# The gate's exponentials behind the gelus of shared chunk 4 instead of chunk 2

### Which function is being tuned?

```python
gate_probs = softmax(x @ gate_w.T)               # 16 experts
top_v, top_i = top_k(gate_probs, 4)
top_v = softmax(top_v)                           # a second softmax over the 4
combine = einsum('tk,tke->te', top_v, one_hot(top_i, 16))
for e in range(16):
    routed += combine[:, e:e+1] * _mlp(x, re_w1[e], re_b1[e], re_w2[e], re_b2[e])
for j in range(2):
    shared += _mlp(x, se_w1[j], se_b1[j], se_w2[j], se_b2[j])
return routed + shared / 2                       # _mlp: gelu(x @ w1 + b1) @ w2 + b2
```

### What was edited?

The call of `gates()` moves, in ScalarE's order, from behind the gelus of chunk 2 to behind those of chunk 4. No other engine's program changes.

```diff
                 after(act, f2_psum, c, 10 ** 6)
                 for n in range(SH * FB if c else 0):
                     gelu(c, n)
-                if c == 2:
+                if c == 4:
                     gates()
```

### Where does the old version spend its time?

How to read it: one execution, slowest core, us unless ns; L and a number is a source line. 1 busy time by engine, 2 the same in 40 slices (tenths; PEclk the granted TensorE clock), 3 DMA queues, 4 the chain that set the end, 5 groups by cost and what they waited for, 6 DMA issues and landing times.

```text
span 697.0 us, 17965 instructions
## 1 busy us (share of the span) xinstructions
PE 619.7 (89%) x4936; PEld 505.5 (73%) x4937; DVE 331.5 (48%) x1195; ACT 414.1 (59%) x1242; POOL 337.7 (48%) x404
## 2 busy tenths in 40 slices
PE   4769989999987898599989999999999999999497
PEld 1446677777774765376689998999999999899232
DVE  1536768888885337510024444444444444444143
ACT  2749999999995443434425555555555555555254
POOL 1069600347777678773014444444444444444354
PEclk9659999999999899699999999999999999999699
DMA  8990000001111112211102222222222222211697
GB/s 171 330 261 3 3 1 3 19 25 50 49 48 47 41 42 70 76 47 42 46 12 59 69 64 62 64 60 64 61 64 61 64 62 62 62 51 35 150 242 190
DMA packets 53721, 51.10 MB, mean 73 GB/s; under 512 B 11136, under 2 KB 43233, under 8 KB 53617
## 3 DMA queue, kind: packets, MB, share of 16 engines
q1 hardware_dynamic: 42874, 33.20, 19.3%
q0 software_dynamic: 10496, 16.95, 8.3%
q10 hardware_dynamic: 279, 0.07, 0.1%
HBM read 31.28 MB, written 21.00 MB: 75 GB/s over the span
## 4 chain that ended last, share of the span: by engine, by line
PE 64%; ACT 19%; issue 6%; DMA 4%; DVE 4%; SPq 2%; POOL 0%; ACTq 0%; DVEq 0%
PE ps L787 21%; PE ps L776 17%; ACT w_flat L871 9%; PE ps L591 8%; PE ps L604 7%; DMA w_all<-results 3%; PE ps L767 2%; ACT q_t L903 2%; SPq L425 2%; ACT w_flat L879 2%; PE ps L515 1%; DMA w_flat<-xT 1%; ACT o_t L910 1%; ACT xt_all L926 1%; ACT hg_t L901 1%
## 5 line engine op out<-in xcount | busy, mean ns | idle before, releaser
L953 ACT ACTIVATE hg_t<-ps,w_flat 128x128 f32<-128x128 f32 x544 | 155.0, 368 | 142.7 <-PE ps L776 139.3
L495 POOL DMA_INDIRECT results<-pad_v,xg x136 | 135.0, 992 | 189.8 <-DVE pad_v L1297 187.1
L787 PE MATMUL ps<-w_all,hg_t 128*128 x1088 | 154.3, 285 | 9.1 <-issue 5.8
L470 POOL DMA_INDIRECT ordered<-store,slot_u x128 | 134.3, 1049 | 37.7 <-issue 34.6
L787 PEld LDWEIGHTS ps<-w_all,hg_t 128*128 128x128 f32 x1088 | 131.8, 191 | 24.9 <-issue 22.5
L776 PE MATMUL ps<-w_flat 128*128 128x128 f32 x1088 | 144.3, 276 | 0.8 <-DVE w_flat L1290 0.8
L776 PEld LDWEIGHTS ps<-w_flat 128*128 128x128 f32 x1088 | 132.1, 192 | 1.4 <-DVE w_flat L1290 1.0
L871 ACT ACTIVATE w_flat<-ps,top_s,krec 121x121 f32<-121x121 f32 x256 | 95.8, 485 | 0.3 <-DVE top_s L1127 0.3
L1279 DVE COPY w_flat<-w_all 128x516 f32 x136 | 59.8, 439 | 72.6 <-issue 72.6
L1297 DVE COPY pad_v<-ps 128x128 f32<-128x128 f32 x136 | 39.7, 292 | 93.0 <-PE ps L787 92.6
L591 PE MATMUL ps<-xt_all,w_sb 128*128 128x484 f32 x128 | 59.8, 613 | 12.3 <-ACT act_t L861 12.3
(11 more groups left out here) (175 smaller groups left out, 814.8 us busy)
## 6 DMA issues: line engine op xcount, KB each, us to landing
xg<-ordered SPq DMA_DIRECT2D x136, 64.5 KB
w_all<-results SPq DMA_DIRECT2D x8, 896.0 KB
w_all<-re_w SPq DMA_DIRECT2D x4, 1024.0 KB, 8.5
w_all<-re_w SPq DMA_DIRECT2D x16, 256.0 KB, 7.3
results<-pad_v,xg POOLq DMA_INDIRECT x136
ordered<-store,slot_u POOLq DMA_INDIRECT x128, 2.5
y<-y_all SPq DMA_DIRECT2D x8, 224.0 KB
w_flat<-xT SPq DMA_DIRECT2D x6, 187.5 KB
```

The costliest lines, as they stand in the source:

```text
L470: pool.indirect_dma_start(ordered, bass.IndirectOffsetOnAxis(ap=slot_u[:, k, b:b + 1], axis=0), x2_rows[:, b, :], None).then_inc(sorted_in ...
L495: pool.indirect_dma_start(results, bass.IndirectOffsetOnAxis(ap=xg_ids[:, t % U, C:C + 1], axis=0), yg[:, t % R, :], None).then_inc(yg_out ...
L787: mm = nc.tensor.matmul(ps[:, 4 + r % 2, 0:C], hg_t[:, r % 4, fb, :], w_all[:, e, at:at + C], start=(fb == 0), stop=(fb == FB - 1))
L953: g = nc.scalar.activation(hg_t[:, q % 4, fb, :], ps[:, 2 + q % 2, fb * TS:(fb + 1) * TS], ACT.Gelu, bias=w_t[:, q % 4, F + fb:F + fb + 1])
```

### How long did it take before?

| what | value |
|---|---|
| median of 3 runs (lowest to highest) | 701.88 us (699.74 to 702.63) |
| profiled execution, its span | 699.13 us, 697.0 us |
| PE busy | 619.7 us (89%) |
| ACT busy | 414.1 us (59%) |
| DVE busy | 331.5 us (48%) |
| POOL busy | 337.7 us (48%) |

### What did the forecast say?

TensorE was taken to bound the shared chunks; the old hole's 14.1 us less a new cost of 8.5 us (5.5 hole, 3 low clock) saves 5.6 us, giving 696.3 us, range 693.0 to 699.0.

### Did it help?

New time over old: 0.9894, so faster.

The kernel takes 693.59 us (median of 4 runs, 692.76 to 694.12) against 700.92 us before (699.74 to 702.63, 4 runs). The ratio is 0.9894, 95% interval 0.9865 to 0.9924: 7.3 us or 1.1% faster. The profiled execution took 692.76 us with a span of 690.6 us.

What follows compares the result with a forecast made beforehand.

Steps and rivals of the forecast that it cites:

- The old hole goes whole: Chunk 3's up matmuls: TensorE's 10.9 us idling plus 3.2 us of low clock, 14.1 us together, all goes.
- A new hole from VectorE's order: Ahead of chunk 4's down, waiting for chunk 2's addition behind the first two exponentials: 0.7 + 1.3 + 3.5 = 5.5 us.
- The low clock behind the new hole: Over chunk 4's down matmuls: the clock falls in the new hole too and costs another 3 us.
- the 5.6 us of the sum: Net saving over the shared chunks: 14.1 us removed less new cost of 8.5 us, low clock included.
- the 8.6 us without a fall: Net saving over the shared chunks if the clock stays up in the new hole: 8.6 us.
- The strongest way to no gain: Low clock through chunk 4's down and chunk 5's up, 6.8 us instead of 3; tile loop about 3 us more: 703 us.
- The gain arrives at the end: Shared chunks lie on the end's path up to the routed tiles, so the gain should reach the kernel's end.

### Why was the prediction right, and which term of it missed?

The main cause: TensorE, which bounds the shared experts' chunks (for each, 16 up matmuls, gelus of their products on ScalarE, 64 down matmuls), had a hole of 10.9 us in chunk 3 and then lost 3.2 us to half-speed work. ScalarE, with chunk 3's gelus behind it in its queue, was waiting for the differences that go into the gate's exponentials, and VectorE computed these only behind its tile plan, which says what expert and which rows each routed tile has. The change took that away and put a hole of 5.6 us, and 1.4 us lost to half-speed work, ahead of chunk 4's down matmuls. From chunk 3 to chunk 5 the stretch went from 41.43 to 34.37 us; the kernel went from 700.92 to 693.59 us. Without any hole the stretch is 27.25 us: three kernels that reach this in other ways took 685.2 to 685.6 us, beside runs of the kernel before at 698.71 us.

- **The old hole goes whole: right.** The prediction sized it at 14.1 us, idling and half-speed work together; the stretch without holes is 14.2 us shorter than before. With the differences computed ahead of the plan, and the exponentials left in their old place, ScalarE's wait fell from 14.12 to 0.46 us and the kernel took 685.55 us: the plan in front was the cause, not the place.
- **A new hole from VectorE's order: right in mechanism and size.** VectorE waits for the exponentials with chunk 2's addition behind them, and chunk 4's down waits for that addition. The prediction put the hole at 5.5 us: the last gelu's overhang, a table load, and the way from the first exponential to the end of the addition. It measured 5.60 us. With chunk 2's addition alone put ahead of the wait, the hole was gone and the kernel took 685.16 us, though both table loads stayed.
- **The low clock behind the new hole: the mis-sized term.** The prediction gave it another 3 us, by the old hole's price. The clock did fall, but the down matmuls took 8.65 us where they take 7.29 us at full clock: 1.4 us. That is why the gain was 7.3 us, between the 5.6 us of the sum and the 8.6 us without a fall. The price can be read as half of the work that ran at clock 0.50: 6.0 us of it before (3.0), 2.9 us after (1.45). The prediction took the length of a low stretch from one place in one execution as if it were a constant. That the clock would fall at all it argued from the old hole, where it fell 3.3 us in; here it fell 5.1 us in, with 0.5 us of the hole left, so this part came out right with some luck.
- **The number.** The forecast of 696.3 us lay 2.7 us above the result: 1.7 us of that is gain that was not forecast, for the most part the low clock, and 1.0 us is the time before, which the forecast took as 701.88 us and a fourth run put at 700.92 us.
- **The strongest way to no gain: it did not come.** It had the low clock hold through all 13.6 us of chunk 4's down and chunk 5's up matmuls, and the tile loop lose about 3 us more. The clock was low through 2.9 us of work, and the part from the first tile on took no longer.
- **The gain arrives at the end: right.** The first tile's matmul came at 349.40 us instead of 355.09 us, and from there to the end took 341.2 us against 341.9 us.

The Trainium skill, in "ScalarE: Activation LUTs", section "What ACT_TABLE_LOAD costs", gives a switch of table sets as about 1.28 us for the load and 1.38 us for a drain, 2.66 us in all. The load's 1.28 us agrees with this trace; the drain does not show in it: from the end of the last gelu (295.14) to the start of the exponential (296.45) there are 1.31 us. The hole estimated with the page's sum would be 6.9 us; 5.60 us was measured, and the measurement decides.

### What carries over to other kernels?

A side computation that shares an in-order engine with the main chain holds up everything behind it, on each engine that it crosses: look for the place where its input is already there when the queue comes to it, and where nothing urgent stands behind its answer. Here this place was one chunk earlier than the change put it (13.5 us gained instead of 7.3 us, each beside its own runs of the kernel before), and moving one addition ahead of the wait did as much. When an engine's wait is taken away, follow the semaphores of the engine that now waits instead. By the same order the exponentials cannot go one chunk further, behind chunk 5's gelus: these need up matmuls that stand behind chunk 4's down, which waits for the addition that waits for the exponentials, so the kernel would never end. This is argued from the program and was not tried.

### What did the runs show of the hardware?

In the three executions of the table the cost of the low clock behind a hole did not go with the hole's length alone. The granted clock was 1.00 or, behind some idling, 0.50 of full speed, that is 2.4 and 1.2 GHz:

| hole before TensorE's work | idle us | clock fell, us into the hole | us of work at clock 0.50 | cost, us |
|---|---|---|---|---|
| kernel before, up matmuls behind the hole | 10.9 | 3.3 | 6.0 | 3.2 |
| kernel after, down matmuls | 5.6 | 5.1 | 2.9 | 1.4 |
| kernel after with two VectorE reductions more ahead of the addition, down matmuls | 10.4 | 4.1 | 3.8 | 1.9 |

The cost is what the matmuls behind the hole took over their time at full clock. Each row is one execution, and what sets the time at clock 0.50 stays open. The Trainium skill, in "TensorE: Matmul & The Clock Gate", section "What's actually happening", says that the count of slow matmuls at a start varies between runs of one kernel, 6, 11 or 14 in its case. These rows, of three kernels, vary by a factor of two; that the same kernel would vary so from run to run was not measured here.
